# A conditioned attention kernel: new orders of the engines' steps, and the first units written out

### Which function is being tuned?

```python
# x (128, 32, 256), t_emb (128, 256); 16 query heads, 4 key/value heads of 16 channels
proj = t_emb @ W_ada.T + b_ada
scale, shift = proj[:, :256], proj[:, 256:]
h = (x - mean(x)) * rsqrt(var(x) + 1e-5)
h = h * (1 + scale[:, None]) + shift[:, None]
q, c_kv = heads(h @ Wq.T), h @ Wkd.T
k, v = heads(c_kv @ Wku.T), heads(c_kv @ Wvu.T)
q, k = rope(q), rope(k)
attn = softmax(q @ k.T / 4)          # 32 x 32 for each batch row and head; nothing is masked
out = x + merge(attn @ v) @ Wo.T
```

### Which lines change?

TensorE's step puts `qkv` last; ScalarE, VectorE and GpSimd have new orders and new distances (`ROUND` 3 to 4, `QKV` 2 to 3, `MOD` 4 to 5, rope and turns split into k and q). `v_bd_sb` has 8 buffers for 4. The stages of the first units stand written out, in an order of their own, ahead of step 0; ScalarE there makes the statistics of units 0 and 1 before it copies the weights. `rstd` still takes four units at a time.

```diff
-V_BUFFERS = 4
+V_BUFFERS = 8
-STATS, RSTD, NORM, XT, MOD, ROUND, QKV, TURN, SCORES, HEADS, OUT, RES = 11, 7, 6, 5, 4, 3, 2, 1, 0, -1, -2, -3
+MEAN, VARIANCE, RSTD, NORM, XT, MOD, SHIFT, ROUND = 12, 11, 7, 6, 5, 5, 4, 4
+QKV, K_ROPE, K_TURN, Q_ROPE, Q_TURN, SCORES, HEADS, OUT, RES = 3, 3, 2, 2, 1, 0, -1, -2, -3
...
@@ GpSimd
             def step(turn, i):
-                groups(rstd, turn, i, RSTD_BEFORE, RSTD, QUAD)
-                at(k_rope, turn, i, QKV)
-                at(shift, turn, i, MOD)
-                at(q_rope, turn, i, QKV)
-                at(h_low, turn, i, MOD)
+                at(shift, turn, i, SHIFT)
+                if (i + RSTD) % QUAD == 0 and (not isinstance(turn, int) or i + RSTD < UNITS):
+                    rstd(turn * BODY + (i + RSTD), (i + RSTD) % BODY, QUAD)
+                at(q_rope, turn, i, Q_ROPE)
+                at(h_low, turn, i, ROUND)
+                at(k_rope, turn, i, K_ROPE)
+            rstd(0, 0, 1)
+            rstd(1, 1, 1)
+            shift(0, 0)
+            h_low(0, 0)
...
@@ VectorE
             def step(turn, i):
                 at(residual, turn, i, RES)
-                at(k_turn, turn, i, TURN)
+                at(q_turn, turn, i, Q_TURN)
                 at(row_max, turn, i, SCORES)
                 at(subtract_max, turn, i, SCORES)
-                at(q_turn, turn, i, TURN)
-                at(mod, turn, i, MOD)
+                at(k_turn, turn, i, K_TURN)
                 at(inverse, turn, i, HEADS)
                 at(divide, turn, i, HEADS)
                 at(y_turn, turn, i, HEADS)
+                at(mod, turn, i, MOD)
...
@@ ScalarE
             def step(turn, i):
-                at(h_high, turn, i, ROUND)
-                at(mean, turn, i, STATS)
-                at(norm, turn, i, NORM)
-                at(variance, turn, i, STATS - 1)
-                at(qk_out, turn, i, QKV)
-                at(v_blocks, turn, i, QKV)
-                at(exps, turn, i, SCORES)
+                at(variance, turn, i, VARIANCE)
+                at(norm, turn, i, NORM)
+                at(qk_out, turn, i, QKV)
+                at(h_high, turn, i, ROUND)
+                at(exps, turn, i, SCORES)
+                at(v_blocks, turn, i, QKV)
+                at(mean, turn, i, MEAN)
+            mean(0, 0)
+            variance(0, 0)
+            mean(1, 1)
+            variance(1, 1)
+            norm(0, 0)
+            w_kv_out()
+            w_qkv_high()
+            shift_out()
+            norm(1, 1)
...
+            for u in range(8, VARIANCE):
+                mean(u, u)
+                variance(u, u)
+            norm(5, 5)
+            mean(VARIANCE, VARIANCE)
             steps(act, step)
...
@@ TensorE
             def step(turn, i):
                 at(scores, turn, i, SCORES)
                 at(heads_out, turn, i, HEADS)
-                at(qkv, turn, i, QKV)
-                at(diff_t, turn, i, SCORES)
                 at(project, turn, i, OUT)
                 at(xhat_t, turn, i, XT)
+                at(diff_t, turn, i, SCORES)
+                at(qkv, turn, i, QKV)
...
+            xhat_t(0, 0)
+            xhat_t(1, 1)
+            qkv(0, 0)
+            qkv(1, 1)
+            xhat_t(2, 2)
+            xhat_t(3, 3)
+            qkv(2, 2)
+            xhat_t(4, 4)
             steps(pe, step)
```

More of the change, by code:

```diff
@@ L36 @@
 ROOT_D = 16.0
-STATS, RSTD, NORM, XT, MOD, ROUND, QKV, TURN, SCORES, HEADS, OUT, RES = 11, 7, 6, 5, 4, 3, 2, 1, 0, -1, -2, -3
+MEAN, VARIANCE, RSTD, NORM, XT, MOD, SHIFT, ROUND = 12, 11, 7, 6, 5, 5, 4, 4
+QKV, K_ROPE, K_TURN, Q_ROPE, Q_TURN, SCORES, HEADS, OUT, RES = 3, 3, 2, 2, 1, 0, -1, -2, -3
 BODY = 8
-FIRST, LAST = -NORM, UNITS - RES
+LAST = UNITS - RES
 FIRST_FULL = 5
-LAST_FULL = FIRST_FULL + (UNITS - STATS - FIRST_FULL) // BODY * BODY
-STATS_BEFORE = {-6: (0, 1), -5: (1, 2), -4: (2, 4), -3: (4, 6), -2: (6, 8), -1: (8, 10), 0: (10, 11)}
-RSTD_BEFORE = {-6: (0, 1), -5: (1, 2), -4: (2, 4), -3: (4, 6), -1: (6, 8)}
+LAST_FULL = FIRST_FULL + (UNITS - MEAN - FIRST_FULL) // BODY * BODY
 WARM = 9
@@ L181, in steps @@
         def steps(eng, step):
-            for i in range(FIRST, FIRST_FULL):
+            for i in range(FIRST_FULL):
                 step(0, i)
@@ L193, in at @@
                 stage(turn * BODY + (i + ahead), (i + ahead) % BODY)
[L195 to L202, removed]
         block = ctx.enter_context(nc.Block())
@@ L326, in step @@
             def step(turn, i):
-                groups(rstd, turn, i, RSTD_BEFORE, RSTD, QUAD)
-                at(k_rope, turn, i, QKV)
-                at(shift, turn, i, MOD)
-                at(q_rope, turn, i, QKV)
-                at(h_low, turn, i, MOD)
+                at(shift, turn, i, SHIFT)
[8 more added lines that the diff above has]
+            h_low(0, 0)
+            shift(1, 1)
+            rstd(2, 2, 2)
+            k_rope(0, 0)
+            h_low(1, 1)
+            shift(2, 2)
+            q_rope(0, 0)
+            h_low(2, 2)
+            rstd(4, 4, 2)
+            k_rope(1, 1)
+            shift(3, 3)
+            q_rope(1, 1)
+            h_low(3, 3)
+            k_rope(2, 2)
+            rstd(6, 6, 2)
             steps(pool, step)
@@ L422, in step @@
                 at(residual, turn, i, RES)
-                at(k_turn, turn, i, TURN)
+                at(q_turn, turn, i, Q_TURN)
                 at(row_max, turn, i, SCORES)
                 at(subtract_max, turn, i, SCORES)
-                at(q_turn, turn, i, TURN)
-                if isinstance(turn, int) and i == -MOD:
-                    scale()
-                at(mod, turn, i, MOD)
-                if isinstance(turn, int) and i == -MOD:
-                    w_qkv_low()
+                at(k_turn, turn, i, K_TURN)
                 at(inverse, turn, i, HEADS)
@@ L434, in step @@
                 at(y_turn, turn, i, HEADS)
+                at(mod, turn, i, MOD)
+            scale()
+            mod(0, 0)
+            w_qkv_low()
+            mod(1, 1)
+            k_turn(0, 0)
+            mod(2, 2)
+            mod(3, 3)
+            q_turn(0, 0)
+            k_turn(1, 1)
+            mod(4, 4)
             steps(dve, step)
@@ L441, in _, with w_kv_out, w_qkv_high, shift_out @@
             act.dma_start(const_in_sb[:], consts).then_inc(const_in, 16)
[L442 to L457, removed]
+            def w_kv_out():
+                act.wait_ge(kv_done, 1)
+                act.activation(w_qkv_sb[:, :, DQ:], pt_ps[:, 0:KT * 2 * GD].rearrange("p (k n) -> p k n", k=KT),
+                               ACT.Copy).then_inc(w_ready, 1)
+            def w_qkv_high():
+                act.wait_ge(w_q_in, 16)
+                act.wait_ge(w_ready, 1)
+                act.activation(w_hi_sb[:], w_qkv_sb[:], ACT.Copy).then_inc(w_hi_done, 1)
+            def shift_out():
+                act.wait_ge(const_in, 16)
+                act.wait_ge(ada_done, 2)
+                for k in range(KT):
+                    act.activation(shift_sb[:, k], y_ps[:, k * P:(k + 1) * P], ACT.Identity,
+                                   bias=b_ada_sb[:, KT + k:KT + k + 1]).then_inc(shift_ready, 1)
+            def mean(u, n):
+                p, at_n = n % LOADS, n % STAT_BUFFERS
                 if later(u, STAT_BUFFERS):
                     act.wait_ge(rstd_done, u - STAT_BUFFERS + 1)
[L461 to L467, removed]
+                if later(u, 1):
+                    act.wait_ge(mean_done, u)
+                act.wait_ge(x_in[p], (16 // LOADS) * (u - p) + 16)
+                act.wait_ge(const_ready, 3)
                 act.activation(unused_sb[:, 0], x_sb[:, bass.ds(u, 1), :].rearrange("p u d -> p (u d)"), ACT.Copy,
@@ L472, in variance @@
                 at_n = n % STAT_BUFFERS
+                if later(u, 1):
+                    act.wait_ge(stats_done, u)
+                act.wait_ge(mean_done, u + 1)
+                act.wait_ge(const_ready, 3)
                 act.activation(unused_sb[:, 1], x_sb[:, bass.ds(u, 1), :].rearrange("p u d -> p (u d)"), ACT.Square,
@@ L475, in variance, with norm @@
                                accum_out=var_sb[:, at_n:at_n + 1]).then_inc(stats_done, 1)
-            def norm_ready(u, n):
+            def norm(u, n):
+                at_n = n % STAT_BUFFERS
                 act.wait_ge(rstd_done, u + 1)
@@ L481, in norm_ready @@
                     act.wait_ge(xt_done, u - 1)
-            def norm(u, n):
-                at_n = n % STAT_BUFFERS
+                act.wait_ge(const_ready, 3)
                 act.activation(
@@ L523, in step @@
             def step(turn, i):
[L524 to L528, removed]
-                at(h_high, turn, i, ROUND)
[L530 to L540, removed]
-                    at(mean, turn, i, STATS)
-                at(norm, turn, i, NORM)
-                if not ahead_of_loop:
-                    at(variance, turn, i, STATS - 1)
-                at(qk_out, turn, i, QKV)
-                at(v_blocks, turn, i, QKV)
-                at(exps, turn, i, SCORES)
```

(54 more changed lines are left out.)

### Where does the old version spend its time?

How to read it: one execution, slowest core, us unless ns; L and a number is a source line. 1 busy time by engine, 2 the same in 40 slices (tenths; PEclk the granted TensorE clock), 3 DMA queues, 4 the chain that set the end, 5 groups by cost and what they waited for, 6 DMA issues and landing times.

```text
span 200.5 us, 4334 instructions
## 1 busy us (share of the span) xinstructions
PE 162.0 (81%) x1062; PEld 143.1 (71%) x1062; DVE 130.0 (65%) x292; ACT 118.4 (59%) x389; POOL 145.6 (73%) x281
## 2 busy tenths in 40 slices
PE   7601625878999899899898899989998899889782
PEld 7500423666888788788887788778888889778671
DVE  0120002577887788778786888688877788867762
ACT  2436678866777677757675777577664564434110
POOL 4153558798889888888798889888997797965200
PEclk9975555899999999999999999999999999999999
DMA  5960000000132122222322222221111112121102
GB/s 200 300 194 0 0 0 16 13 16 13 31 75 71 41 82 75 48 61 72 83 48 62 66 68 66 61 66 41 42 35 43 43 39 65 18 67 39 39 26 78
DMA packets 28448, 12.06 MB, mean 60 GB/s; under 512 B 19536, under 2 KB 28176, under 8 KB 28432
## 3 DMA queue, kind: packets, MB, share of 16 engines
q1 hardware_dynamic: 28144, 11.12, 21.0%
q10 hardware_dynamic: 288, 0.76, 1.0%
HBM read 5.57 MB, written 4.19 MB: 49 GB/s over the span
## 4 chain that ended last, share of the span: by engine, by line
POOL 34%; PE 26%; issue 19%; ACT 15%; DVE 4%; POOLq 1%; ACTq 1%
POOL h_sb L279 7%; POOL k_swap_sb L307 6%; PE s_ps L587 5%; PE o_ps L633 5%; PE qkv_ps L611 4%; POOL k_rope_sb L300 4%; POOL rstd_sb L269 4%; ACT unused_sb L473 4%; POOL q_rope_sb L320 4%; POOL h_lo_sb L291 4%; PE y_ps L646 4%; ACT unused_sb L468 4%; ACT xhat_sb L485 4%; PE pt_ps L622 3%; PE o_ps L555 2%
## 5 line engine op out<-in xcount | busy, mean ns | idle before, releaser
L587 PE MATMUL s_ps<-k_bd_sb,q_t_sb 128*128 128x128 f32 x256 | 37.1, 289 | 13.5 <-issue 9.7
L587 PEld LDWEIGHTS s_ps<-k_bd_sb,q_t_sb 128*128 128x128 f32 x256 | 31.9, 195 | 20.6 <-issue 15.9
L320 POOL TENSOR_TENSOR q_rope_sb<-qk_sb,const_in_sb 128x512 f32<-128x512 f32 x32 | 41.0, 1283 | 0.0
L495 ACT ACTIVATE h_hi_sb<-h_sb 128x256 fp32r<-128x256 f32 x32 | 13.4, 417 | 39.0 <-POOL h_sb L279 39.0
L633 PE MATMUL o_ps<-w_o_sb,y_t_sb 128*128 128x256 f32 x128 | 33.1, 381 | 0.8 <-DVE x_sb L407 0.8
L646 PE MATMUL y_ps<-v_bd_sb,prob_t_sb 128*128 128x68 f32 x256 | 32.3, 269 | 0.0
L646 PEld LDWEIGHTS y_ps<-v_bd_sb,prob_t_sb 128*128 128x128 f32 x256 | 31.1, 192 | 0.2 <-ACT prob_t_sb L521 0.2
L371 DVE TENSOR_REDUCE max_sb<-s_ps 128x16 f32<-128x512 f32 x32 | 21.9, 686 | 12.1 <-PE s_ps L587 12.0
L300 POOL TENSOR_TENSOR k_rope_sb<-qk_sb,const_in_sb 128x128 f32<-128x128 f32 x32 | 14.6, 457 | 20.8 <-ACT qk_sb L503 20.8
L356 DVE STREAM_TRANSPOSE k_t_sb<-k_rope_sb 128x128 f32<-128x128 f32 x32 | 10.0, 311 | 28.0 <-POOL k_rope_sb L313 27.8
L512 ACT ACTIVATE v_bd_sb<-qkv_ps 32x64 f32<-32x64 f32 x128 | 27.4, 214 | 1.1
(11 more groups left out here) (47 smaller groups left out, 278.6 us busy)
## 6 DMA issues: line engine op xcount, KB each, us to landing
x_sb<-x SPq DMA_DIRECT2D x32, 128.0 KB, 2.3
out<-x_sb SPq DMA_DIRECT2D x32, 128.0 KB, 1.7
k_bd_sb<-k_t_sb SPq DMA_DIRECT2D x128, 16.0 KB, 1.8
ada_sb<-ada_t ACTq DMA_DIRECT2D x1, 640.0 KB, 4.4
w_qkv_sb<-w_q_t SPq DMA_DIRECT2D x1, 256.0 KB, 4.8
w_o_sb<-w_o_t SPq DMA_DIRECT2D x1, 256.0 KB, 3.6
const_in_sb<-consts ACTq DMA_DIRECT2D x1, 100.0 KB, 4.4
w_kv_sb<-w_kv SPq DMA_DIRECT2D x1, 96.0 KB, 4.8
```

Source lines behind the costliest of these rows:

```text
L320: pool.tensor_tensor(q_rope_sb[:, p].rearrange("p r s c -> p s r c"), qk_sb[:, p, 0:DQ].rearrange("p (r c) -> p r c", c=HD).unsqueeze(1).b ...
L587: last = pe.matmul(s_ps[:, g * P:(g + 1) * P], q_t_sb[:, p, g * J:(g + 1) * J].rearrange("p j t -> p (j t)"), k_bd_sb[:, p, g].rearrange(" ...
```

### How fast was the old version?

| what | value |
|---|---|
| time, median of 3 runs | 204.79 us (202.9 to 204.99) |
| the profiled execution: its time, its span | 202.46 us, 200.5 us |
| busy: TensorE, VectorE, ScalarE, GpSimd | 81%, 65%, 59%, 73% |
| 15 to 37 us: TensorE busy, granted clock | 10.0 of 22 us, 0.50 to 0.51 |
| 52 to 180 us: TensorE, GpSimd busy | 117.8, 108.9 of 128 us |
| one unit's two x transposes (L596), at 100.23 us | 0.38 us |
| one `h_high` (L495), at 101.94 us | 0.42 us |

### What was predicted before the run?

The prediction took waits between ScalarE and GpSimd to bound the old steady step, and a new ring through TensorE and ScalarE the changed one. 204.8 - 6 (start) + 4 (steady part) gave about 203.0 us, range 197.0 to 208.5.

### Did it help?

The edit saved 3.5% of the run time.

The changed kernel takes 196.64 us (median of 4 runs, 196.59 to 196.76) for 203.84 us before (4 runs, 202.38 to 204.99): the ratio is 0.9651, with a 95% interval of 0.9574 to 0.9728, so it is faster by 3.5%. The profiled execution took 196.66 us with a span of 194.9 us.

The account below looks back on a forecast made before the run.

Parts of the forecast that it names:

- The new ring: After the change: qkv ends TensorE's step, then ScalarE's qk_out, h_high, exps before heads_out; step about 5.2 us, +4 us.
- What set the step before: Steady part of the kernel before: a ring of waits between ScalarE and GpSimd, with a step of 5.06 us.
- The floor: TensorE's work back to back in one step of the kernel before, summed over its stages: about 4.75 us.
- The start: First units: earlier statistics, interleaved with the projections, bring the second scores to about 33.5 us for 39.5, -6 us.
- The tail stays: End of the kernel, after the steady steps: claimed unchanged, with no term in the sum.

### Why the prediction missed, and what made the kernel faster

**The main cause.** The kernel got faster by 3.5% (203.84 to 196.64 us) at its two ends, not in its steady part. By the starts of single units' scores, the start is 4.7 us shorter, the last four steps 3.4 us, and the 25 steps between are 2.5 us longer. In those 25 steps the change took one wait away and made a somewhat larger one. Before, TensorE idled 8.8 us there ahead of the scores (13.3 us in the whole span), for keys that come by a long way: projections, copy out of PSUM, k rope, turn, four block copies by DMA. The change projects and turns k a step sooner, and that wait is zero. But with the projections last in TensorE's step, ScalarE's copy of their result stands ahead of the exponentials, and TensorE idles 10.7 us there ahead of the heads for those (12.2 us in the whole span). Both halves were shown by taking one wait away at a time. With half of the key copies left out, the kernel before took 194.86 us and its idle time ahead of the scores was 0.7 us in the whole span. With only the exponentials put ahead of that copy on ScalarE, the changed kernel took 186.92 us and the 12.2 us were 0.7 us. With the projections put back to their old place right behind the heads, and all else of the change kept, the kernel took 180.58 us. So the new distances, starts and orders of the other engines are worth far more than was measured, and the new place of the projections gives back about 16 us, 13.4 of them in the steady steps. No run took the new distances, the doubled buffers of v and the new place of output apart.

**The new ring: right.** The prediction said that the exponentials would now wait for the end of the projections, by 0.42 us more than the scores can hide, and that a step would take about 5.2 us, 4 us more over the steady part. The wait in the trace is 0.43 us a step, the step 5.12 us, the loss 2.5 us. That 0.42 and 0.43 agree so closely is luck: from the end of the projections to the heads the forecast had 1.55 us and the trace has 1.31, and of the scores 1.13 us were to hide it where 0.88 do, since they start before the projections end.

**What set the step before: wrong.** The prediction put the old step of 5.0 us down to a ring of GpSimd's rope and shift and ScalarE's rounding and statistics, as the chain of waits suggested with its shares. With half of the key copies left out the step fell from 5.02 to 4.84 us with that ring untouched. The trace had the sign of it: 13.3 us of TensorE's idle time were ahead of the scores, of which 9.7 us were put down to "issue"; without half of the copies those 9.7 us were 0.4, so that the name stood for a wait for a DMA here.

**The floor: too high.** TensorE's work back to back was put at 4.75 us a step. With the projections in their old place a step takes 4.51 us, start to start. The two terms that were too large are the scores (1.13 for 0.90 us) and the x transposes (0.38 for 0.22): durations of matmul groups that overlap the next group were added, where the distances between their starts are what a step pays. The projections (1.10 for 1.22 us) and the differences (0.43 for 0.50) were put a little too low. The trace before had shown it: its steps that end without a wait ahead of the scores took 4.42 to 4.70 us.

**The start: right in kind, too large.** Predicted was the second scores at 33.5 us for 39.5, 6 us sooner; they came at 34.9, 4.6 us sooner. With the weights alone put back ahead of ScalarE's first statistics they came at 36.6 us and the kernel took 198.85 us: about a third is the early statistics. The rest lies in the other new orders of the first units, which have to fit each other: with ScalarE's old order against TensorE's new one the second scores came at 44.5 us and the kernel took 206.64 us. The first scores had come 7.5 us sooner (26.52 for 34.04 us), and 2.9 us of that were lost ahead of the second, where TensorE waited 3.2 us for a normalised x; with the projections in their old place the second scores came at 32.17 us. How the rest divides between engines stays open.

**"The tail stays": the step that failed.** The prediction gave the end nothing, and no reason for it. The end gave 3.4 us. Before, the last scores kept coming 4.7 us apart, though TensorE had less and less to do, because each waited for its key copies (TensorE idled 0.33 to 1.30 us ahead of each of the last four scores, 2.5 us in all). After, the last two come 3.47 and 3.15 us apart: the exponentials' wait ends with the last projections, which come a step sooner, and the keys are there. By the two traces the 3.4 us are those 2.5 us, a wait of 0.7 us for the differences, and the projections of one unit (1.1 us), which the change does before this stretch, less 0.9 us of waits for the exponentials. Putting only the turn of k back to its old place brought 1.4 us of it back (198.06 us); leaving out half of the copies in the kernel before shortened its end by 2.8 us. So this miss has the same root as the one on the old step: the wait for the keys was not seen. The forecast sum was -6 + 4 = -2 us; the measured one is -4.7 + 2.5 - 3.4 = -5.6 us of span. The start was forecast 1.3 us too good and the steady part 1.5 us too bad, which nearly cancel by luck; the end is almost the whole miss of the sum. The rest of the distance to 203.0 us is the base: 204.8 us stood for the kernel before, whose median with all four runs is 203.84 (202.38 to 204.99), and the execution whose span is compared took 202.46 us, 1.4 us less than that median.

The Trainium skill, on the page "Perfetto Trace Analysis", section "Optimization Strategy", says to look at the gaps of the engine that should be full, and that one gap repeating can mean that there isn't memory for the next tile. The first half would have led to the key copies here. The second did not apply: the repeated 0.43 us went away with the order of the projections alone, with all buffers as they were.

### What carries over to other kernels?

In a kernel of engines that each run a fixed step, write down for each stage what other engines must do between its end and the use of its result, and put stages with a long way behind them early. A stage at the end of one engine's step delays its reader on the next engine, and with it all that stands behind that reader there; moving either of the two is a remedy (180.58 and 186.92 us here for 196.64). When a change takes a wait away, look at once for the wait that replaces it on the same engine, and judge the first and last steps apart from the middle: they have other limits, and here all of the gain. A share in the chain of waits is not yet a limit; the gaps of the fullest engine, with "issue" read as "not known", say more.

### What did the runs show of the hardware that was not expected?

- Four 16 KB copies from one queue took 2.54 us to issue, 0.6 us each, and each landed 1.8 us after its issue; leaving two of the four out made the kernel before 4.6% faster. The Trainium skill's page "DMA: Bandwidth & Descriptors", section "Anatomy of one DMA — SWDGE (gpsimd) path", gives about 2.0 us of fixed cost for a DMA on that path and about 50 ns of it for the sequencer. No run here shows that path: the copies were issued by SyncE, where the issue itself took 0.6 us.
- In the profile of the kernel before, 9.7 of the 13.3 us that TensorE idled ahead of the scores were named "issue" and 3.6 DMA; with half of the key copies left out, 0.4 and 0.3 us were left of them.
- The granted clock of TensorE was 0.50 to 0.51 (1.2 GHz) from 15 to about 36.5 us in both kernels; a start that is 4.7 us shorter brought it back no sooner. In the changed kernel TensorE had stood still for 3.2 us up to 31.65 us. With its projections in their old place it had no wait longer than 0.4 us from 26.3 to 33.2 us, and the granted clock was 1.00 (2.4 GHz) from about 31.6 us on.
